# LoRA merge spread over the block attention's first steps, and that attention's weights and first tokens made in the last feed-forward group

**Trace summary.** The page is one execution under the profiler, slowest core; times in us unless marked ns, Lnnn a source line. Parts: engine busy times, 40 slices in busy tenths (PEclk is TensorE's granted clock), DMA queues, the critical chain, the costliest instruction groups (busy, mean ns, idle before and its releaser), DMA issues.

```text
span 2363.8 us, 36031 instructions
## 1 busy us (share of the span) xinstructions
PE 2265.4 (96%) x13942; PEld 1877.9 (79%) x13942; DVE 1015.0 (43%) x2530; ACT 717.0 (30%) x1548; POOL 762.5 (32%) x668
## 2 busy tenths in 40 slices
PE   6999997989999899999999999999999998999999
PEld 5888886778888778888888888877778776888887
DVE  2333234336566633233242222458777775232221
ACT  1212110035445422121111111136666664121111
POOL 5500001524444572000640000536666667700000
PEclk9999998599999999999999999999999999999999
DMA  5200002800000031000220000100000001300000
GB/s 159 64 0 0 0 1 86 300 1 2 0 0 1 4 109 33 1 0 0 81 68 1 0 0 0 54 19 2 2 3 2 2 2 50 86 18 18 0 18 18
DMA packets 39712, 71.17 MB, mean 30 GB/s; under 512 B 5248, under 2 KB 7040, under 8 KB 39584
## 3 DMA queue, kind: packets, MB, share of 16 engines
q1 hardware_dynamic: 28560, 49.36, 7.2%
q10 hardware_dynamic: 11024, 20.06, 2.4%
HBM read 56.76 MB, written 12.65 MB: 29 GB/s over the span
## 4 chain that ended last, share of the span: by engine, by line
PE 85%; DVE 6%; issue 4%; POOL 2%; ACT 2%; DMA 1%; SPq 0%; DVEq 0%; POOLq 0%; ACTq 0%
PE ps L227 41%; PE ps L244 20%; PE ps L634 6%; PE ps L1218 3%; PE ps L1256 3%; PE ps L1241 2%; PE ps L1227 2%; PE ps L1632 2%; PE ps L1272 2%; PE ps L212 1%; DVE sb_a_p L1476 1%; PE ps L1289 1%; POOL sb_a_p L607 1%; PE ps L1629 1%; DVE sb_a_sums L937 1%
## 5 line engine op out<-in xcount | busy, mean ns | idle before, releaser
L227 PE MATMUL ps<-sb_ffn_xT_hi,sb_ffn_gate_hi 128*128 128x512 f32 (+1 forms) x704 | 275.6, 391 | 2.4 <-DVE sb_ffn_xT_lo L348 2.4
L244 PE MATMUL ps<-sb_ffn_down_hi,sb_ffn_hT_hi 128*128 128x512 f32 (+1 forms) x704 | 276.3, 392 | 0.0
L227 PE MATMUL ps<-sb_ffn_xT_lo,sb_ffn_gate_hi 128*128 128x512 f32 (+1 forms) x704 | 274.9, 391 | 0.0
L227 PE MATMUL ps<-sb_ffn_xT_hi,sb_ffn_gate_lo 128*128 128x512 f32 (+1 forms) x704 | 274.9, 390 | 0.0
L227 PE MATMUL ps<-sb_ffn_xT_hi,sb_ffn_up_lo 128*128 128x512 f32 (+1 forms) x704 | 274.2, 389 | 0.0
L227 PE MATMUL ps<-sb_ffn_xT_lo,sb_ffn_up_hi 128*128 128x512 f32 (+1 forms) x704 | 274.1, 389 | 0.0
L244 PE MATMUL ps<-sb_ffn_down_hi,sb_ffn_hT_lo 128*128 128x512 f32 (+1 forms) x704 | 274.1, 389 | 0.0
L244 PE MATMUL ps<-sb_ffn_down_lo,sb_ffn_hT_hi 128*128 128x512 f32 (+1 forms) x704 | 274.1, 389 | 0.0
L227 PE MATMUL ps<-sb_ffn_xT_hi,sb_ffn_up_hi 128*128 128x512 f32 (+1 forms) x704 | 274.0, 389 | 0.0
L302 ACT ACTIVATE sb_ffn_hT_hi<-sb_ffn_act 128x512 fp32r<-128x512 f32 (+1 forms) x176 | 111.2, 632 | 523.9 <-DVE sb_ffn_act L361 523.9
L361 DVE SCALAR_TENSOR_TENSOR sb_ffn_act<-ps,sb_ffn_act 128x512 f32<-128x512 f32 (+1 forms) x88 | 60.8, 691 | 430.3 <-PE ps L227 430.3
(11 more groups left out here) (173 smaller groups left out, 4575.2 us busy)
## 6 DMA issues: line engine op xcount, KB each, us to landing
sb_ffn_stage<-in_L_gate SPq DMA_DIRECT2D x20, 256.0 KB, 2.7
sb_ffn_stage<-in_L_up SPq DMA_DIRECT2D x20, 256.0 KB, 2.7
sb_ffn_stage<-in_L_down SPq DMA_DIRECT2D x20, 256.0 KB, 2.6
sb_ffn_stage<-merged_gate SPq DMA_DIRECT2D x20, 256.0 KB, 2.7
sb_ffn_stage<-merged_up SPq DMA_DIRECT2D x20, 256.0 KB, 2.7
sb_ffn_stage<-merged_down SPq DMA_DIRECT2D x20, 256.0 KB, 2.6
sb_a_stage<-in_a_w SPq DMA_DIRECT2D x18, 256.0 KB, 5.4
out<-sb_x SPq DMA_DIRECT2D x4, 1024.0 KB, 4.3
```

What stands on the lines that cost most here:

```text
L227: last = pe.matmul(ps[0:width(m), 2 * (m % 2) + i, :], w[a][:, c:c + width(m)], M.xT[b][:, k, :], start=(k == 0 and q == 0), stop=(k == KD ...
L244: last = pe.matmul(ps[:, 4 + t, :], M.hT[a][0:width(m), m % HR, t * P:(t + 1) * P], M.down[b][0:width(m), m, :], start=(m == 0 and q == 0) ...
```

**Starting point.**

| what | value |
|---|---|
| median of 3 runs | 2366.92 us |
| profiled execution, its own time | 2365.7 us |
| its span in the trace | 2363.8 us |
| granted clock of TensorE, mean | 0.98 of full speed |
| busy share of TensorE (products) | 96% |
| VectorE, ScalarE, GpSimd busy | 43%, 30%, 32% |
| DMA | 71.17 MB, mean 30 GB/s |

**Task.**

```python
x = x + 0.5 * _L0_ffn_ref(_layernorm(x), Wg, Wu, Wd, ag, au, ad)   # 512 -> 1376 -> 512
x = x + _L0_attn_ref(_layernorm(x), ...)                           # conv of 3 taps, 16 heads, blocks of 128 tokens
x = x + 0.5 * _L0_ffn_ref(_layernorm(x), ...)
x = x + 0.5 * _L1_ffn_ref(_layernorm(x), ...)
x = x + _L1_attn_ref(_layernorm(x), ...)
x = x + 0.5 * _L1_ffn_ref(_layernorm(x), ...)

def _matmul_lora(x, w, a, b, scale=1.0):        # in _L1_ffn_ref, for gate, up and down
    out = jnp.einsum('bsd,hd->bsh', x, w)
    out = out + jnp.einsum('bsr,hr->bsh', jnp.einsum('bsd,rd->bsr', x, a), b) * scale
    return out
```

**Change tried.** The merge is no longer a phase. Its 33 tiles are dealt over the steps (-1, 0) to (2, 1) of the block attention, up to three places in each step, with one product in a bank that the step leaves free and VectorE's add later in the same or the next step; SyncE carries its loads and stores. The attention's weight tiles are staged in two buffers and split by GpSimd while the last feed-forward group of f0 runs, each when that group has left its place; the statistics, normalisation, transposes and hi and lo parts of the first 256 tokens are made in that group too, as a1's already were (`attn_first_tokens_vector` is the former `attn1_first_tokens_vector` with an offset). The loop before sequence 2 is unrolled one iteration further. The waits for the stores of merged weights stand ahead of f01, on three engines.

```diff
     M.pT = mem.put("a0_pT", [P, 2, BLK, 2 * UPAIRS, P])
     assert mem.at <= F.down_end
-    M.stages = Memory(nc, F.hT_at).put("a0_stage", [P, STAGES0, D])
-    M.stage = [M.stages[:, i, :] for i in range(STAGES0)]
+    M.stages = Memory(nc, F.stage_at).put("a0_stage", [P, 2, D])
+    M.stage = [M.stages[:, i, :] for i in range(2)]
+    M.spare = [F.zone["gate"][1] + 9 * TILE_BYTES, F.zone["up"][1] + 9 * TILE_BYTES, F.stage_at,
+               F.stage_at + TILE_BYTES] + [F.hT_at + i * TILE_BYTES for i in range(4)]
+    M.factors_at = F.hT_at + 4 * TILE_BYTES
     return M
...
-def attn0_load(sp, s, M, A):
+def attn0_load(sp, s, M, A, f, passes):
     sp.dma_start(M.bias[:, :], A["a0_bias"]).then_inc(s.b_in, 16)
+    sp.wait_ge(f.w_split, passes * NM * 3)
+    for u in range(W0_COLS // D):
+        if u >= 2:
+            sp.wait_ge(s.w_split, u - 1)
+        sp.dma_start(M.stage[u % 2], A["a0_w"][:, u * D:(u + 1) * D]).then_inc(s.w_in[u % 2], 16)
+    sp.wait_ge(f.up_done, NM * NG * passes)
     sp.dma_start(M.proj_b[:, :], A["a0_proj_b"].partition_broadcast(P)).then_inc(s.b_in, 16)
-    for u in range(W0_COLS // D):
-        if u >= STAGES0:
-            sp.wait_ge(s.w_split, u - STAGES0 + 1)
-        sp.dma_start(M.stage[u % STAGES0], A["a0_w"][:, u * D:(u + 1) * D]).then_inc(s.w_in[u % STAGES0], 16)
+    sp.wait_ge(s.w_split, W0_COLS // D)
 TURN0 = 3
...
-    for i in range(-3, 1):
+    for i in range(-2, 2):
         body(i)
-    with engine.Fori(1, NSEQ - 3) as i:
+    with engine.Fori(2, NSEQ - 3) as i:
         body(i)
...
-def attn0_pool(pool, s, M, C, X, rstd):
-    zeroed = [part[:, :, c:c + 1] for part in M.xT for c in (0, SEQ + 1)]
...
+def attn0_pool(pool, s, M, C, X, f, passes, rstd):
     for u in range(W0_COLS // D):
-        stage = M.stage[u % STAGES0]
-        pool.wait_ge(s.w_in[u % STAGES0], 16 * (u // STAGES0 + 1))
+        pool.wait_ge(f.up_done, NM * (NG * passes - 1) + u // 2 + 1)
+        pool.wait_ge(s.w_in[u % 2], 16 * (u // 2 + 1))
         hi, lo = (part[:, :] for part in M.w[u])
-        pool.tensor_scalar(hi, stage, 1.0, 0.0, ALU.mult, ALU.add).then_inc(s.w_hi, 1)
+        pool.tensor_scalar(hi, M.stage[u % 2], 1.0, 0.0, ALU.mult, ALU.add).then_inc(s.w_hi, 1)
         pool.wait_ge(s.w_hi, u + 1)
-        pool.tensor_tensor(lo, stage, f32(hi), ALU.subtract).then_inc(s.w_split, 1)
-        if u == 2 * STAGES0:
-            attn_rstd(pool, s, M, C, 0, NT, 1)
-    pool.wait_ge(s.zeros, len(zeroed))
+        pool.tensor_tensor(lo, M.stage[u % 2], f32(hi), ALU.subtract).then_inc(s.w_split, 1)
+        if u == 11:
+            attn_rstd(pool, s, M, C, 0, EARLY, 1)
+    pool.wait_ge(f.up_done, NM * NG * passes)
+    for part in M.xT:
+        for c in (0, SEQ + 1):
+            pool.memset(f32(part[:, :, c:c + 1]), 0.0).then_inc(s.zeros, 1)
+    attn_rstd(pool, s, M, C, EARLY, NT, 2)
+    pool.wait_ge(s.zeros, 4)
     pool.wait_ge(s.b_in, 32)
...
@@ -623,8 +637,47 @@
     attn0_loop(pool, step)
-def attn0_tensor(pe, s, M, C, ps, transposes, gate_up):
+def attn0_first_tokens_tensor(pe, s, M, C, ps):
+    for t in range(QT):
+        pe.wait_ge(s.xn, t + 1)
+        for k in range(KD):
+            last = pe.transpose(ps[:, 2 + t, k * P:(k + 1) * P], M.xn[:, t, k * P:(k + 1) * P], C.ident[:, :])
+        last.then_inc(s.t_done, 1)
+MERGES = {(-1, 0): (0, 2, 2), (-1, 1): (1, 0, 2), (-1, 2): (1, 0, 2), (-1, 3): (1, 0, 2), (0, 0): (1, 1, 2),
+          (0, 1): (1, 0, 1), (0, 2): (0, 0, 1), (0, 3): (1, 0, 1), (1, 0): (1, 0, 1), (1, 1): (1, 0, 1),
+          (1, 2): (0, 0, 1), (1, 3): (1, 0, 1), (2, 0): (1, 0, 1), (2, 1): (1, 0, 1)}
+def merges_at(i, c, place):
+    if not isinstance(i, int) or (i, c) not in MERGES:
+        return range(0)
+    first = sum(sum(n) for at, n in MERGES.items() if at < (i, c)) + sum(MERGES[i, c][:place])
+    return range(first, first + MERGES[i, c][place])
+def merge_bank(u):
+    two = sum(sum(n) for at, n in MERGES.items() if at <= (0, 0))
+    one = sum(sum(n) for at, n in MERGES.items() if at <= (0, 1))
+    return (4 if u % 2 else 6) if u < two else 6 if u < one else 7
+def attn0_tensor(pe, s, M, C, ps, merge, transposes, gate_up):
+    def merges(i, c, place):
+        for u in merges_at(i, c, place):
+            if merge_bank(u) == 7 and place == 2:
+                if c == 2:
+                    pe.wait_ge(*((s.res, QT * i) if i else (s.xT_lo, QT * 2 + 1)))
+                elif c == 3:
+                    pe.wait_ge(s.xT_lo, QT * (i + 3))
+                else:
+                    pe.wait_ge(s.conv_lo, 3 * (i + 1) + c + 2)
+            merge.product(u, merge_bank(u))
...
+        if isinstance(i, int):
+            merge.settle()
         if n == 0:
...
@@ -768,6 +831,7 @@
             queries_keys(n, UPAIRS * u)
         if exists(i):
             turn(i, c)
+        merges(i, c, 0)
         if exists(n):
             queries_keys(n, UPAIRS * u + 1)
         if c == 2 and exists(i - 1):
@@ -775,12 +839,13 @@
         n, u = unit_of(i, c + 2)
         if exists(n):
             scores(n, u)
-        if c == 2 and exists(i + 2):
+        if c == 2 and exists(i + 2) and not first_tokens(i + 2):
             tokens(i + 2, 0)
-        if c == 3 and exists(i + 2):
+        if c == 3 and exists(i + 2) and not first_tokens(i + 2):
             tokens(i + 2, 1)
         if c == 0 and exists(i + 1):
             convolve(i + 1, 0)
+        merges(i, c, 1)
         n, u = unit_of(i, c - 1)
         if exists(n):
             weigh(n, u)
@@ -794,6 +859,7 @@
         n, u = unit_of(i, c - 2)
         if exists(n):
             join(n, u)
+        merges(i, c, 2)
         if isinstance(i, int) and (i, c) == (NSEQ - 1, 2):
             pe.wait_ge(s.s_read, C_UNITS * NSEQ)
             transposes(0)
...
+def attn0_first_tokens_scalar(act, s, M, ps):
+    for t in range(QT):
+        act.wait_ge(s.t_done, t + 1)
+        act.activation(M.xT[0][:, :, 1 + t * P:1 + (t + 1) * P], ps[:, 2 + t, :].rearrange("p (k c) -> p k c", k=KD),
+                       ACT.Copy).then_inc(s.xT_hi, 1)
...
             normalise(i + 2, 0)
             normalise(i + 2, 1)
         if exists(i):
             turned(i, c)
+        for m in merges_at(i, c, 0):
+            merge(m, merge_bank(m))
         if c == 2 and exists(i - 1):
             residual(i - 1, 0)
         n, u = unit_of(i, c + 1)
...
             convolved(i + 1, 0)
+        for m in merges_at(i, c, 1):
+            merge(m, merge_bank(m))
         n, u = unit_of(i, c - 1)
         if exists(n):
             out_rests(n, u)
...
+        for m in merges_at(i, c, 2):
+            merge(m, merge_bank(m))
         if isinstance(i, int) and i == NSEQ - 1:
             if c == 0:
                 statistics()
...
-    dve.wait_ge(s.rstd, 1)
+    dve.wait_ge(s.rstd, 2)
     attn0_loop(dve, step)
...
-def attn1_first_tokens_vector(dve, s, M, X, ps, m, f, passes):
+def attn_first_tokens_vector(dve, s, M, X, ps, m, f, passes, at):
...
     M = Fields()
-    M.slot = mem.put("merge_slot", [P, MERGE_SLOTS, D])
-    M.factor = {n: mem.put(f"merge_{n}", [RANK, INTER if n in ("gate_b", "up_b", "down_a") else D])
-                for n in ("gate_a", "gate_b", "up_a", "up_b", "down_a", "down_b")}
+    M.slot = [nc.alloc_sbuf_tensor_at(f"sb_merge_slot{i}", [P, D], FP32, offset=at) for i, at in enumerate(M0.spare)]
+    mem = Memory(nc, M0.factors_at)
+    M.narrow, M.wide = mem.put("merge_narrow", [P, D]), mem.put("merge_wide", [P, INTER])
+    M.factor = {}
+    for kind, row in FACTOR_ROWS.items():
+        rows = slice(row, row + RANK)
+        M.factor[f"{kind}_a"] = (M.wide if kind == "down" else M.narrow)[rows, :]
+        M.factor[f"{kind}_b"] = (M.narrow if kind == "down" else M.wide)[rows, :]
     return M
...
-def merge_scalar(act, s, M, raw, merged):
+def merge_traffic(sp, s, M, A, raw, merged, f, passes):
     def load(u):
         rows, n = merge_shape(*MERGE_TILES[u])
-        act.dma_start(M.slot[0:rows, u % MERGE_SLOTS, 0:n], merge_tile(raw, *MERGE_TILES[u]))\
+        sp.dma_start(M.slot[u % MERGE_SLOTS][0:rows, 0:n], merge_tile(raw, *MERGE_TILES[u]))\
             .then_inc(s.raw_in[u % MERGE_SLOTS], 16)
-    for u in range(MERGE_SLOTS):
+    for u in range(4):
+        load(u)
+    sp.wait_ge(f.acc_done, NG * GT * passes)
+    for n, dst in M.factor.items():
+        sp.dma_start(dst, A[f"L1_{n}"]).then_inc(s.factors_in, 16)
+    for u in range(4, MERGE_SLOTS):
         load(u)
     for u, tile in enumerate(MERGE_TILES):
         rows, n = merge_shape(*tile)
-        act.wait_ge(s.merged, u + 1)
-        act.dma_start(merge_tile(merged, *tile), M.slot[0:rows, u % MERGE_SLOTS, 0:n])\
+        sp.wait_ge(s.merged, u + 1)
+        sp.dma_start(merge_tile(merged, *tile), M.slot[u % MERGE_SLOTS][0:rows, 0:n])\
             .then_inc(s.stored[u % MERGE_SLOTS], 16)
         done = u - MERGE_SLOTS // 2
         if done >= 0 and done + MERGE_SLOTS < len(MERGE_TILES):
```

(126 more changed lines are left out.)

17 lines of the change are left out of this document (2 added, 15 removed).

**Effect.** Run time went down by 1.7%.

| | before | after |
|---|---|---|
| median | 2368.68 us (4 runs) | 2326.74 us (4 runs, 2326.11 to 2327.95) |
| profiled execution, its own time | 2365.7 us | 2326.58 us |
| its span | 2363.8 us | 2324.6 us |
| mean granted clock | 0.98 | 0.99 |

The ratio is 0.9827, with a 95% interval of 0.9814 to 0.9841: 42 us faster, 48 forecast. The chain of waits of the kernel after, from 380 to 780 us (start, us, what), has the rows that answer to the earlier trace rows; a run of 36 products is the first convolution of one sequence.

What follows compares the result with a forecast made beforehand. The gap before the attention was taken as bound by merge traffic and clock-halved products. 75 us gained, less 4, 17 and 6, gives 48 us (2 us lost and 2 us gained elsewhere): 2319 us, range 2304 to 2335.

Steps and rivals of the forecast that it cites:

- The path of the gain: Weights and first tokens made before the feed-forward ends, first convolution 75 us earlier; merge tiles dealt over attention steps, mostly idle first.
- the 78.6 us ahead of the attention: Gap from last down product (389.4 us) to first convolution (467.96), filled by the merge; claimed bound by traffic and clock-halved products.
- one residual of two VectorE operations: Behind the last down product: the first convolution waits only for two operations of about 0.7 us, starting at about 393 us.
- The longer last feed-forward group: Last feed-forward group before the attention, slightly longer; together with late factors it may cost 2 us.
- the late factors: Merge factors arriving late; together with a slightly longer last feed-forward group they may cost 2 us.
- 4 us for 13 tiles in the first period: First sequence's attention steps, 232 matmuls against 373 in steady ones: 13 tiles mostly fill idle time, charged 4 us.
- 2 us for a returning clock: First convolution gets its full clock back, 6.17 against 4.47 us: a gain of 2 us.
- 17 us of products: The other 20 tiles, in attention steps where TensorE is nearly always busy, at an estimated 0.85 us each at full clock.
- 6 us of waits: Same 20 tiles: about 0.3 us each, a product or its bank's next use waiting for VectorE's 692 ns add.
- The rival that every tile's product, add and handshake run in series: All 33 tiles cost 0.85 + 1.5 us each, 78 us; time stays about 2370 us; within 0.2% got chance 0.02.

**Why the prediction was right, and where its terms were off.**

The main cause of the 42 us: the merge no longer stands alone ahead of the attention, where its 33 products took 56.65 us at a granted clock of 0.50, with the DMA engines busy 0.94 of the time, and the attention's weights and first tokens are ready when the feed-forward ends. Dealt over the attention's first steps the same tiles cost 24.4 us. With the early weights and tokens kept and the merge put ahead again in one piece, the kernel took 2349.8 us, against about 2369 before and 2326.7 with the merge spread: about 20 us come from the early weights and tokens and 23 us from spreading. Each would be worth about 25 us without a loss in the second attention (5.6 and 7.5 us in these two kernels), which the forecast didn't have. The path of the gain was forecast rightly. From the 48 us forecast to the 39.2 us between the two profiled spans, 2.6 us were lost at the start, 1.9 in the first period and 7.5 in the second attention, and 0.7 us in the next four periods and 2.5 us at the attention's end were won. (A period is the time from one sequence's first convolution to the next one's.) That the range still held is owed to its width, not to a term for that attention.

- The forecast called the 78.6 us ahead of the attention bound by traffic and by products at half clock. The chain of the kernel before puts 56.65 us of them down to the products, back to back on TensorE, 15.0 us to the wait until the factors had landed, and 6.9 us to what followed the last product. The traffic was close behind and not what set the pace.
- The forecast put the first convolution at about 393 us, 75 us earlier, with one residual of two VectorE operations behind the last product. It came at 395.59 us, 72.4 us earlier. The mis-sized term is that residual: 3.6 us were left for it behind the last down product, and 5.5 us measured. The residuals of four token tiles run one after another, as the chain of the kernel after from 386 to 441 us shows; eight operations, from 390.11 to 395.54 us:

```profile
390.11 0.71 DVE ps L374
390.84 0.69 DVE sb_x L376
391.54 0.62 DVE ps L374
...
394.84 0.70 DVE sb_x L376
```

- The kernel before already had these eight, from 389.42 to 394.85 us, so they could have been read there.
- The longer last feed-forward group, forecast at up to 2 us with the late factors, came to 0.7 us (its last product ends at 390.08 us, against 389.40).
- The forecast charged 4 us for 13 tiles in the first period, which mostly fill idle time. The period, which holds 14, grew by 5.9 us. Without any merge it took 43.1 us at a granted clock of 0.82, against 38.8 us at 0.91 in the kernel before, with the same 227 matmuls; so the tiles cost between 1.6 and 5.9 us, and how much of the growth is the clock stays open. That they fill idle time is right: TensorE was idle 9.3 us of the period without them and 1.9 us with them. The forecast's 2 us for a returning clock did not come, as the first convolution took 6.06 us (6.17 before).
- The forecast charged 17 us of products and 6 us of waits for the 20 tiles in the busy steps. The second to fifth periods grew by 22.3 us together. The sum is right, its split is off: against the kernel without the merge TensorE's busy time there grew by 20.6 us, 1.1 us a tile where 0.85 was forecast, and its idle time by 1.9 us. With products cut to a quarter of their columns the busy time still grew by 9.2 us, so part of a product's time does not shrink with its columns.
- The rival that every tile's product, add and handshake run in series in all 33 places, 78 us, is refuted by the 24.4 us.
- What the forecast missed is the second attention, whose code did not change and which took 396.9 us in place of 389.3. Of these 7.5 us, 5.9 lie in the two periods in which VectorE's loop branches back. The change puts 48 instructions more into VectorE's program ahead of that loop. After each of the two taken branches VectorE then waited 2.9 to 3.0 us and, 0.2 us on, 2.2 us more, with an instruction load in each stretch. From 1697 to 1720 us TensorE was busy 19.03 of 23 us at a granted clock of 0.93; in the matching 23 us of the kernel before it was busy 20.21 us at 1.00. With 16 idle instructions added ahead of that loop the second wait was gone, the attention took 390.4 us and the kernel 2322.5 us. With 48 added to the kernel before, it showed both waits, took 395.5 us in the attention and 5.1 us more in all. Of the 6.1 us by which the attention grew there, 4.6 lie in the two periods with a taken branch, in a kernel with nothing of the change. So the loss at the branches goes with how many instructions stand ahead of the loop. The Trainium skill, in "Runtime: NRT & Kernel Launch", section "Instruction fetch mechanics", states that instructions arrive in 16 KiB blocks of 256 and that a taken branch to a block not held must wait for a load; the trace agrees, with one packet of 0.02 MB on the instruction queue in the stretch of each wait. Where the block's edge lies in this loop is inferred from the short run between the two waits, not read.
- The other 1.5 us of the second attention lie ahead of its first output projection, where the granted clock was 0.83 for the first 10 us in place of 1.00. The 16 added instructions left them as they were, and the kernel before with 48 added had them too. What moved the clock there was not tested.
- The attention's end gave 2.5 us back (46.6 us of lead against 44.1 at the eighth sequence). All kernels with early weights and tokens have it: from the eighth sequence to the statistics ahead of the second attention they took 806.6 to 807.1 us, the kernel before 809.3 and its copy with 48 idle instructions 808.4. Its cause was not tested.

**What to carry to other kernels.**

Work that stands alone between two stages and runs on TensorE at half clock is expensive there (56.65 us for 33 products, with the traffic close behind); dealt over steps that have idle time and the full clock it cost 24.4 us. The first term to check is the serial tail (here four residuals, 5.4 us) that the next stage still waits for. When a program with loops is changed, compare also the stages whose code is the same: here 48 instructions more ahead of a loop cost about 3 us at each taken branch, and a few idle instructions where that engine waits anyway were enough to tell.

**What was not expected of the hardware.**

A taken branch cost VectorE about 3.0 us of waiting for instructions, and 5.2 us (3.0 + 2.2) in the kernels with 48 instructions more ahead of the loop; with 64 more the second wait was gone. A merge product with a quarter of the columns still kept TensorE busy for 0.5 us, against 1.1 us for the whole one. The same 227 matmuls of the attention's first period took 38.8, 40.4, 42.8 and 43.1 us in four kernels, at granted clocks of 0.91, 0.88, 0.82 and 0.82, where TensorE was busy 31 to 34 us of it: differences of 4 us in such a stage are no evidence for a cause.
